# Audio tower: gated experts of a batch and delta projections in one stage, and solutions kept in 64-column tiles

## The chip, the cores and the metric

One core of a Trainium2 chip runs the whole kernel as one program. The time is the device time of an execution in microseconds (us). Three runs of the kernel before took 1882.38, 1885.52 and 1891.4 us; the median is 1885.52.

## What is computed

Two layers over `h`, 8 batches of 750 rows of 128 numbers. The part that the change touches is the end of the first layer and the second layer's attention:

```python
h = h + L0_ffn(layernorm(h))        # a gated expert per batch
    scores = softmax(mean(x, axis=1) @ Wg + bg); idx = argmax(scores); gate = scores[idx]
    y = gate * (x @ We[idx] + be[idx])
h = h + L1_attn(layernorm(h))       # delta rule, 8 heads of 16
    q, k, v = x @ Wq, x @ Wk, x @ Wv;  beta = sigmoid(x @ Wb);  q, k normalized by head
    for t in range(L):
        u_t = beta_t * (v_t - k_t S);  S = S + k_t^T u_t;  o_t = q_t S
    out = (layernorm(o) * g + b) @ Wo
h = h + L1_ffn(layernorm(h))        # 64 experts, 2 per row, 240 slots each
```

All is in float32, but for one-hot and counting matrices (bf16).

## The kernel before, in words

The kernel is a chain of stages. Each stage is a block in which the five engines run their own instruction lists and meet by semaphores; at its end (class `Memory`, line 63) all engines meet at a barrier and the stage's buffers and semaphores are freed. `h` stays in SBUF as 48 tiles of 125 rows, 6 tiles for each batch. The stages in order: convolution, layer norm scalars, head vectors, attention, layer norm scalars "ln2", `expert_of_batch`, layer norm scalars "ln3", `delta_projections`, `triangular_coefficients`, `delta_rule`, `finish`, `experts`, `combine`.

**Layer norm scalars** (L229). VectorE turns the statistics of all 48 tiles into mean and variance, ScalarE takes the square root, VectorE the inverse and one refinement step.

**`expert_of_batch`** (L767). GpSimd fills two DRAM tensors with zeros (14 MB, 12 transfers, L810) while the others work. Two batches at a time VectorE normalizes (L761), TensorE transposes (L832), ScalarE copies out and sums (L868). The scores of all batches give the gates and the index of each batch's expert (L904 to L921), gates first, index after. SyncE then reads eight indices one after another and issues for each a load of the expert's weights `w_sel` (64 KB) and of its bias row `b_sel` (L821, L823); everyone waits for all sixteen transfers (`picked`, 32 * B, L844 and L923). VectorE scales all of `w_sel` by the gates (L925), TensorE spreads the bias rows over partitions (L846), ScalarE scales them (L881). Then for each batch: ScalarE copies the transposed input (L889), TensorE multiplies 6 tiles (L857), VectorE adds the bias to `h` (L934), adds the product (L939) and takes the statistics (L944).

**`delta_projections`** (L957), one batch at a time. TensorE's list for a batch: keys and queries of 6 tiles (L1035), transposes of the batch before's normalized keys and queries (L1020), first half of the rates (L1027), values (L1043), second half of the rates (L1027), transposes of the next batch's normalized input (L1010). ScalarE's: squares (L1087), keys out (L1072), root of the norms (L1092), queries out (L1072), both rates (L1081), next input out (L1065). VectorE's: normalize the next batch (L761), sum the squares (L1119), reciprocal (L1123), scale keys and queries (L1129), values out (L1137), add a bias row to `h` (L1143). SyncE stores the keys to DRAM (L996). VectorE makes that bias row (`ln_b @ Wo`) at the start (L1148, L1150).

**`delta_rule`** (L1325) walks 75 chunks of 10 columns. GpSimd copies keys and values of a chunk into a ring (L1403, L1404) and writes the solution `u` of the chunk before back over the values (L1412, `u_all = v_all`, L1327).

**`finish`** (L1578). The 750 columns of a batch are tiles of 30 and then 12 times 60 columns (L1572), taken in 7 groups g of one or two tiles (L1573). A written-out list of turns orders every engine; a turn works on three batches at once. With b the turn's number:

- batch b: `from_state` (L1715), `dots` (L1700, key by query products), `mask` (VectorE, L1928), `weigh` (L1727), group by group; `dots` of a group waits for the mask of the group before;
- batch p = b - 1: outputs turned (L1742) and their statistics (L1939), projection (L1751), residual (L1956), statistics, normalized rows (ScalarE, L1872), the rows transposed (`x_turned`, L1764) and copied out (`x_kept`, L1858), a second copy of the rows (`second_rows`, L1878);
- batch pp = b - 2: `scores` (L1773), `chosen` (L1974 to L1982), `marked` (L1986), `counted` (L1997 to L2003), `ranks` (L1781), `ranked` (L2008), `placed` (L2015 to L2026), after which GpSimd writes the rows to their slots with 12 indirect DMAs (L1664).

The solutions of batch b + 1 are turned from columns to rows by products with the identity (`u_turned`, L1685), 13 of them, one per tile of 60 columns, placed at partitions 0 and 64; ScalarE copies them out (L1837).

The order within a turn, VectorE's part:

```python
mask(b, g)                      # each g
g == 0: chosen(pp)
g == 1: o_statistics(p, 0); marked(pp)
g == 2: o_statistics(p, 1); variance(p); counted(pp)
g == 3: inverse_root(p, 0); residual(p, 0)
g == 4: residual(p, 1); h_statistics(p); variance(p)
g == 5: inverse_root(p, 1); shifted(p); ranked(pp)
g == 6: placed(pp)
```

## Time and profile before

| | |
|---|---|
| median of three runs | 1885.52 us |
| the profiled execution, own time | 1894.9 us |
| its span, first to last instruction | 1893.1 us |
| mean granted TensorE clock | 0.739 |
| busy: TensorE, VectorE, ScalarE, GpSimd | 74%, 53%, 49%, 22% |

Read the shares with care: they are means over stages with different limits. The work is a chain of stages with barriers, so a stage's length counts in full, and inside a stage the question is which wait ends last. Matmul records show busy time as pipelined work, so TensorE at 74% is not TensorE at its peak. The granted clock is given as a share of full speed: 0.50 is the lower of its two levels (1.2 GHz), 1.00 the higher (2.4 GHz).

### The profile page before, as it was taken

How to read it: one execution, taken by the hardware profiler on the slowest of the kernel's cores; microseconds unless marked ns; L12 is line 12 of the kernel's file. 1: busy time of each engine (PE TensorE's matmuls, PEld its weight loads, DVE VectorE, ACT ScalarE, POOL GpSimd, SP SyncE). 2: the span in 40 equal slices, each digit the busy share in tenths (PEclk: the TensorE clock that was granted, in tenths of full speed). 3: DMA queues.
4: the chain of work that ended last, by engine and by line, in shares of the span. 5: the costliest groups of instructions: out<-in, count | busy, mean ns of one | idle time of the engine just before them, and what ended most of it. 6: DMA issues, size and time to landing. Idle time of an engine off the chain costs nothing. (4 is left out here: it accounts for less than half of the span.)

```text
span 1893.1 us, 54568 instructions
## 1 busy us (share of the span) xinstructions
PE 1397.2 (74%) x16680; PEld 952.1 (50%) x16680; DVE 1005.8 (53%) x4272; ACT 922.6 (49%) x2423; POOL 420.6 (22%) x575
## 2 busy tenths in 40 slices
PE   8655499999996347745647999998877740899990
PEld 4343134443443245523336777776555530899990
DVE  1378323333334266559957999885556660233333
ACT  1143399999995213452323444443222220777760
POOL 0032200000001000035611111111054544355550
PEclk9876599999998568877755555555656555899995
DMA  3012533333330700113342332331011113876747
GB/s 77 4 49 98 103 50 50 49 49 49 49 49 21 288 7 25 32 54 152 167 167 69 88 88 76 80 88 29 2 29 26 31 27 125 246 206 208 209 128 200
DMA packets 152213, 167.79 MB, mean 89 GB/s; under 512 B 47855, under 2 KB 128957, under 8 KB 150206
## 3 DMA queue, kind: packets, MB, share of 16 engines
q1 hardware_dynamic: 132390, 133.98, 26.5%
q0 software_dynamic: 13504, 26.54, 4.4%
q10 hardware_dynamic: 6232, 6.14, 1.3%
q8 instruction: 50, 0.82, 0.2%
q14 instruction: 37, 0.30, 0.1%
HBM read 101.67 MB, written 66.53 MB: 89 GB/s over the span
## 5 line engine op out<-in xcount | busy, mean ns | idle before, releaser
L652 ACT ACTIVATE att_e<-tower_banks,att_guard 125x750 f32<-125x750 f32 x384 | 336.8, 882 | 31.9 <-PE tower_banks L567 29.0
L567 PE MATMUL tower_banks<-att_piece_b,att_piece_a 96*125 96x375 bf16 x768 | 208.1, 355 | 19.6 <-issue 8.0
L567 PEld LDWEIGHTS tower_banks<-att_piece_b,att_piece_a 96*125 96x125 bf16 x768 | 76.0, 137 | 177.5 <-ACT att_e L652 167.8
L581 PE MATMUL tower_banks<-att_e,att_values 125*32 125x375 f32 x1536 | 163.0, 496 | 0.0
L2127 POOL DMA_INDIRECT result_rows<-experts_y,experts_index x128 | 127.9, 999 | 133.5 <-DVE experts_y L2250 111.2
L1664 POOL DMA_INDIRECT slot_rows<-finish_rows,finish_slot_in x96 | 114.8, 1195 | 168.6 <-issue 97.2
L1210 POOL TENSOR_TENSOR coef_products<-delta_values_k_all 128x675 f32 (+8 forms) x72 | 77.4, 1090 | 258.4 <-PEq L1218 196.2
L1442 PE MATMUL tower_banks<-delta_kv,delta_state 32*32 32x10 f32 x4800 | 112.3, 204 | 24.9 <-ACT delta_state L1488 10.8
L2205 ACT ACTIVATE experts_inner<-tower_banks,routing_b 128x240 f32<-128x240 f32 x256 | 105.8, 461 | 46.4 <-PE tower_banks L2160 46.3
L1224 PE MATMUL tower_banks<-coef_products,tower_block_sum 128*128 128x504 f32 (+5 forms) x192 | 81.4, 577 | 63.6 <-ACTq L1262 45.7
L2160 PE MATMUL tower_banks<-experts_xT,experts_w_chunks 128*128 128x240 f32 x512 | 117.8, 374 | 13.3 <-issue 12.6
L1478 ACT ACTIVATE delta_coupling<-tower_banks 128x20 f32<-128x20 f32 x150 | 30.9, 206 | 194.6 <-DVE delta_prod L1539 194.6
L1488 ACT ACTIVATE delta_state<-tower_banks,delta_masks 128x32 f32<-128x32 f32 x596 | 122.1, 291 | 2.2 <-PE tower_banks L1453 2.2
L2168 PE MATMUL tower_banks<-routing_w,experts_inner 128*120 128x128 f32 x1024 | 122.3, 273 | 0.0
L712 DVE COPY att_values<-attention_values_n 125x64 f32 (+1 forms) x96 | 18.7, 195 | 194.2 <-ACT att_e L652 187.6
L1442 PEld LDWEIGHTS tower_banks<-delta_kv,delta_state 32*32 32x32 f32 x4800 | 97.9, 144 | 45.1 <-issue 35.2
L2168 PEld LDWEIGHTS tower_banks<-routing_w,experts_inner 128*120 128x120 f32 x1024 | 116.3, 183 | 0.0
L1453 PE MATMUL tower_banks<-delta_u_rows,delta_k_rows 26*32 26x64 f32 x2400 | 99.1, 307 | 7.6 <-DVE delta_u_rows L1550 5.2
L2160 PEld LDWEIGHTS tower_banks<-experts_xT,experts_w_chunks 128*128 128x128 f32 x512 | 94.4, 195 | 19.4 <-issue 12.9
L2197 ACT ACTIVATE experts_w_chunks<-routing_w 128x512 f32<-128x512 f32 x64 | 72.1, 1126 | 58.2 <-DMA routing_b<-moe_b 57.3
L1434 PE MATMUL tower_banks<-delta_kv,tower_ident 128*128 128x40 f32 x300 | 96.9, 423 | 2.9 <-issue 2.9
L1224 PEld LDWEIGHTS tower_banks<-coef_products,tower_block_sum 128*128 128x128 f32 x192 | 44.7, 260 | 100.3 <-ACTq L1262 63.5
(259 smaller groups left out, 2606.3 us busy)
## 6 DMA issues: line engine op xcount, KB each, us to landing
routing_w<-moe_w SPq DMA_DIRECT2D x128, 256.0 KB
chunk_coefficients<-coef_out SPq DMA_DIRECT2D x8, 2812.5 KB, 8.3
delta_coef<-chunk_coefficients SPq DMA_DIRECT2D x25, 900.0 KB, 5.1
delta_k_rows<-key_rows SPq DMA_DIRECT2D x600, 5.0 KB
head_pieces<-heads_pieces SPq DMA_DIRECT2D x8, 1125.0 KB, 5.3
att_piece_a<-head_pieces SPq DMA_DIRECT2D x96, 93.8 KB
att_piece_b<-head_pieces SPq DMA_DIRECT2D x96, 93.8 KB
slot_rows<-expert_of_batch_zeros POOLq DMA_DIRECT2D x6, 1290.0 KB, 12.2
```

What stands on the lines that cost most here:

```text
L567: mm = nc.tensor.matmul(psum[2 * (q % 2) + half][0:TT, 0:HALF], piece_a[:, g, q, j * TT:(j + 1) * TT], piece_b[:, g, q, half * HALF:(half ...
L581: mm = nc.tensor.matmul(psum[4 + half][32 * q:32 * q + 32, 0:HALF], values[0:TT, s % EBUFS, q, :, :].rearrange("p a f -> p (a f)"), e[0:TT ...
L652: nc.scalar.activation(e[0:TT, s % EBUFS, q, :].rearrange("p (a t) -> p a t", a=2), psum_banks[0:TT, 2 * (q % 2):2 * (q % 2) + 2, 0:HALF], ...
L1224: nc.tensor.matmul(psum[n % RING][:, 0:(hi - lo) * width], block_sum[:], products[:, d % 3, lo * width:hi * width], start=True, stop=True) ...
L1442: mm = nc.tensor.matmul(psum[2 * x + bank][rows, C * b:C * (b + 1)], state[rows, b, :], kv[rows, u, b, 0:C], start=False, stop=True, skip_ ...
L1453: mm = nc.tensor.matmul(state_bank(x, part)[32 * w:32 * w + 32, :], k_rows[rows, u, x * BS // 2 + part, :], u_rows[rows, u, x, part, 0:64] ...
L1488: ins = nc.scalar.activation(state[:, lo:lo + BS // 2, F * head:F * head + F], state_bank(x, part).rearrange("p (b k) -> p b k", k=32)[:, ...
L1664: nc.gpsimd.indirect_dma_start(slots_dram, bass.IndirectOffsetOnAxis(slot_in[0:TT, b % FRESH, a, t:t + 1], 0), rows[0:TT, b % FRESH, a, t, ...
L2127: nc.gpsimd.indirect_dma_start(pairs_dram, bass.IndirectOffsetOnAxis(index[0:HP, u, k:k + 1], 0), y[0:HP, u, k, :], None, bounds_check=B * ...
L2160: nc.tensor.matmul(psum[j][:, 0:SLOTS], w1_chunks[:, u % 2, j, :], xT[:, u % 2, :], start=True, stop=True).then_inc(s["inner_psum"], 1)
L2168: mm = nc.tensor.matmul(psum[6 + u % 2][0:HP, k * D:(k + 1) * D], inner[:, u % 2, j, k * HP:(k + 1) * HP], w2[:, u, j, :], start=(j == 0), ...
L2205: nc.scalar.activation(inner[:, u % 2, j, :], psum[j][:, 0:SLOTS], ACT.Gelu, bias=b1[:, bass.ds(e, 1), j:j + 1].rearrange("p o j -> p (o j ...
```

## The change

1. `expert_of_batch`, the stage "ln3" and `delta_projections` become one stage, `expert_and_projections`.
2. The index of the expert is computed before the gates. Each of the 16 transfers has its own semaphore, and `b_sel` is loaded broadcast to 128 partitions. GpSimd, batch by batch, scales the weights and the bias and adds the bias to `h`; at the end it adds the second bias row too. ScalarE's copy of the transposed input, TensorE's spreading of the bias rows, and VectorE's two bias additions go.
3. The product of the expert for batch b + 2 stands at the end of TensorE's list for batch b; VectorE adds it, takes statistics and moments of batch b + 1 at the start of its list for batch b, and computes that batch's own layer norm scalars between the sum of squares and the reciprocal. ScalarE normalizes (6 activations with scale and bias) between the two rates.
4. `delta_rule` writes `u` into a buffer of its own, `u_all`, of 13 tiles of 64 columns: two margin columns on either side of 60, zeroed at the start by GpSimd.
5. `finish` turns the solutions with 7 transposes of 64 or 128 columns. `dots` of the first group takes 8 products in place of 4, masks and weighing work on rows with the margin.
6. `finish` changes its order: half of `x_turned`, `x_kept` and `second_rows` move to the next turn, `projected(p, 1)` gets a bank of its own, `chosen`, `marked`, `counted`, `ranks` come later, `ranked` and `placed` in the next turn at g = 0.

The diff, cut to its core:

```diff
+            def _(pool):                       # expert_and_projections
...
+                pool.wait_ge(s["gates_kept"], 1)
+                for b in range(B):
+                    pool.wait_ge(w_picked[b], 16)
+                    nc.gpsimd.tensor_tensor(w_sel[:, b, :], w_sel[:, b, :], gates[:, b:b + 1].broadcast_to([128, D]), ALU.mult
+                                            ).then_inc(s["w_gated"], 1)
+                    pool.wait_ge(b_picked[b], 16)
+                    nc.gpsimd.tensor_tensor(b_sel[:, b, :], b_sel[:, b, :], gates[:, b:b + 1].broadcast_to([128, D]), ALU.mult
+                                            ).then_inc(s["b_gated"], 1)
+                    pool.wait_ge(s["b_gated"], b + 1)
+                    rows = h[0:TT, b * NT:(b + 1) * NT, :]
+                    nc.gpsimd.tensor_tensor(rows, rows, b_sel[0:TT, b:b + 1, :].broadcast_to([TT, NT, D]), ALU.add
+                                            ).then_inc(s["bias_added"], 1)
+                pool.wait_ge(s["bias_ready"], 1)
+                for b in range(B):
+                    pool.wait_ge(s["xn_ready"], NT * (b + 1))
+                    nc.gpsimd.tensor_tensor(rows, rows, bwo[0:TT, :].unsqueeze(1).broadcast_to([TT, NT, D]), ALU.add
+                                            ).then_inc(s["biased"], 1)
...
+                def body(b, earlier, follows, after_next):     # TensorE
...
+                    if after_next:
+                        pe.wait_ge(s["v_taken"], b + 1)
+                        weighed(b + 2)
...
                     act.wait_ge(s["kq_psum"], b + 1)           # ScalarE
...
+                    if follows:
+                        root(b + 1)
...
                     rates(b, 0)
+                    if follows:
+                        normalized(b + 1)
                     rates(b, 1)
...
+                    if follows:                                # VectorE
+                        residual(b + 1, y_chain)
                     dve.wait_ge(s["sq_ready"], b + 1)
...
                     dve.sem_inc(s["norm_sq"], 1)
+                    if follows:
+                        scalars(b + 1, y_chain)
                     dve.wait_ge(s["norm_ready"], b + 1)
...
-                    nc.vector.tensor_tensor(rows, rows, bwo[0:TT, :].unsqueeze(1).broadcast_to([TT, NT, D]), ALU.add
-                                            ).then_inc(s["biased"], 1)
...
-                        for r, i in PAIRS_OF_TILES[g]:
-                            lo, n = filled(g, r, i)
-                            mm = nc.tensor.matmul(psum[TURNED][r:r + n, (g % 4) * D:(g % 4 + 1) * D],
-                                                  u_all[:, b, lo:lo + n], ident[:], start=True, stop=True)
+                        lo, n = (0, 64) if g == 0 else (64 * PAIRS_OF_TILES[g][0][1], 128)
+                        mm = nc.tensor.transpose(psum[TURNED][0:n, (g % 4) * D:(g % 4 + 1) * D], u_all[:, b, lo:lo + n], ident[:])
...
+                        if g == 0 and older:                   # TensorE
+                            x_turned(pp, 1)
+                            scores(pp)
                         if g == 0 and last:
                             o_turned(p, 0)
-                        if g == 0 and older:
-                            scores(pp)
...
-                        if g == 3 and older:
-                            ranks(pp)
+                        if g == 6 and older:
+                            ranks(pp)
...
                     if last:                                   # ScalarE
                         o_kept(p)
+                    if older:
+                        x_kept(pp, 0)
+                        x_kept(pp, 1)
+                        second_rows(pp)
...
+                        if g == 0 and oldest:                  # VectorE
+                            ranked(old)
+                            placed(old)
+                        if g == 1 and last:
+                            o_statistics(p, 0)
+                        if g == 1 and older:
+                            chosen(pp)
...
                         if g == 2 and older:
+                            marked(pp)
...
+                        if g == 5 and older:
+                            counted(pp)
```

`expert_and_projections` begins with the same loop over pairs of batches as before; `old` is turn - 3, and VectorE has one turn more.

## Rows read from the trace of the kernel before

**Rows 1.** Windows: length; busy PE, PEld, DVE, ACT, POOL; clock; DMA share; GB/s.

```profile
708.70:813.50 104.80, 77.22 (x298) 53.41 (x298) 61.48 (x106) 40.67 (x94) 0.00 (x0) 0.83 0.11 30
1299.00:1591.00 292.00, 182.92 (x3778) 136.68 (x3778) 155.72 (x622) 66.03 (x185) 119.97 (x105) 0.57 0.10 24
```

**Rows 2.** Timeline around the loads of the experts: start, length, engine, line, operation, idle before.

```profile
637.66 0.38 SPq L821 DMA_DIRECT2D expert_of_batch_w_sel<-moe_we  x1
638.23 1.01 SPq L823 DMA_DIRECT2D expert_of_batch_b_sel<-moe_be  x1
...
655.34 0.27 SPq L823 DMA_DIRECT2D expert_of_batch_b_sel<-moe_be  x1
656.70 1.23 DVE L925 TENSOR_TENSOR expert_of_batch_w_sel<-expert_of_batch_w_sel,expert_of_batch_gates 128x1024 f32<-128x1024 f32 x1 [20.39 <-DMA expert_of_batch_b_sel<-moe_be]
```

**Rows 3.** Windows of 4 us while the zeros are written, and the zeros' transfers.

```profile
645.00:649.00 4.00, 0.00 (x0) 0.00 (x0) 0.00 (x0) 0.00 (x0) 0.00 (x0) 0.50 0.69 259
...
DMA to landing us min/median/max: 5.3/20.2/31.2
```

**Rows 4.** Timeline of the projections: first transposes, keys and queries of batches 0, 2, 7.

```profile
706.17 1.51 PE L1010 MATMUL tower_banks<-tower_ident,proj_xn 125*128 125x125 f32 x6 [14.04 <-DMA proj_w_b<-wb]
...
708.72 5.35 PE L1035 MATMUL tower_banks<-proj_w_kq,proj_xnT 128*125 128x256 f32 x12 [0.61 <-ACT proj_xnT L1065]
...
733.05 2.86 PE L1035 MATMUL tower_banks<-proj_w_kq,proj_xnT 128*125 128x256 f32 x12 [0.95 <-ACT proj_xnT L1065]
...
795.96 4.21 PE L1035 MATMUL tower_banks<-proj_w_kq,proj_xnT 128*125 128x256 f32 x11 [0.95 <-ACT proj_xnT L1065]
```

**Rows 5.** Timeline of VectorE in the projections of batch 2.

```profile
737.55 1.75 DVE L1119 TENSOR_REDUCE proj_norm<-proj_sq 125x96 f32<-125x1536 f32 x1 [1.64 <-ACT proj_sq L1087]
739.71 0.75 DVE L1123 RECIPROCAL proj_norm<-proj_norm 125x96 f32<-125x96 f32 x1 [0.41 <-ACT proj_norm L1092]
...
742.82 1.00 DVE L1137 COPY delta_values_v_all<-tower_banks 128x380 f32 x2 [0.27 <-DVE proj_kqn L1129]
```

**Rows 6.** Timeline: the expert's product at either clock, and VectorE's addition of it.

```profile
677.07 1.57 PE L857 MATMUL tower_banks<-expert_of_batch_w_sel,expert_of_batch_xT 128*125 x12 [1.41 <-ACT expert_of_batch_xT L889]
678.78 1.02 DVE L939 TENSOR_TENSOR tower_h<-tower_h,tower_banks 125x384 f32 x2
...
689.21 2.92 PE L857 MATMUL tower_banks<-expert_of_batch_w_sel,expert_of_batch_xT 128*125 x12 [2.21 <-ACT expert_of_batch_xT L889]
```

**Rows 7.** Timeline of `finish`: six-column scalars, statistics and the normalized rows.

```profile
1545.70 1.26 DVE L1964 BATCH_NORM_STATS2 tower_stats<-tower_h 125x6 f32<-125x128 f32 x6
...
1548.20 0.19 DVE L1949 RECIPROCAL tower_rstd<-finish_tmp 125x6 f32<-125x6 f32 x1 [0.33 <-ACT finish_tmp L1864]
...
1494.50 2.41 ACT L1872 ACTIVATE finish_rows<-tower_h,finish_shift,tower_rstd 125x128 f32<-125x128 f32 x6
```

**Rows 8.** GpSimd's products; VectorE's normalizing in `expert_of_batch`, ns min/median/max.

```profile
L1210 POOL TENSOR_TENSOR coef_products<-delta_values_k_all 128x600 f32 x8 | 13.4, 1677 | 0.0
...
L761 DVE TENSOR_SCALAR expert_of_batch_xn<-tower_h,tower_mean,tower_rstd x48: 327/342/1869, 609.6 to 628.7; 125x128 f32 x48
```

**Rows 9.** Timeline of one turn of `finish`, its stalls and its two ends.

```profile
1468.49 0.20 ACT L1848 ACTIVATE finish_oT<-tower_banks 128x30 f32<-128x30 f32 x1
1469.46 0.62 PE L1715 MATMUL tower_banks<-delta_values_q_all,delta_values_snaps 32*32 32x60 f32 x16 [2.16 <-ACT finish_oT L1851]
...
1476.99 0.70 PE L1700 MATMUL tower_banks<-finish_qm,delta_values_k_all 32*64 32x120 f32 x16 [2.11 <-DVE finish_pm L1928]
...
1490.05 1.97 PE L1685 MATMUL tower_banks<-tower_ident,delta_values_v_all 128*64 128x128 f32 x14
...
1496.33 0.34 PE L1700 MATMUL tower_banks<-finish_qm,delta_values_k_all 32*64 32x60 f32 x8 [2.37 <-DVE finish_pm L1928]
...
1499.03 0.20 ACT L1848 ACTIVATE finish_oT<-tower_banks 128x30 f32<-128x30 f32 x1
```

**Rows 10.** Timeline of VectorE at the start of `delta_rule`.

```profile
975.47 0.32 DVE L1539 TENSOR_TENSOR delta_prod<-delta_coef,tower_banks 128x50 f32<-128x50 f32 x2 [4.16 <-DMA delta_coef<-chunk_coefficients]
```

More of the change, by code:

```diff
@@ L11 @@
 from concourse import mybir
+from itertools import product as both_loops
 from contextlib import ExitStack
@@ L802, in expert_of_batch, with batches, own @@
                  for dram in (slots_dram, pairs_dram)]
+        def batches(eng, body):
+            body(0, False, True, True)
+            with eng.Fori(1, B - 2) as b:
+                body(b, True, True, True)
+            body(B - 2, True, True, False)
+            body(B - 1, True, False, False)
+        def own(b):
+            return bass.ds(b * NT, NT)
         with nc.Block() as block:
@@ new lines, in _, with root, normalized @@
+                act.wait_ge(s["exp_in"], 1)
+                nc.scalar.activation(picks[:], scores[:], ACT.Exp).then_inc(s["exp_out"], 1)
+                def root(b):
+                    act.wait_ge(s["var_ready"], b + 1)
+                    nc.scalar.activation(tmp[0:TT, own(b)], var[0:TT, own(b)], ACT.Sqrt).then_inc(s["root_ready"], 1)
+                def normalized(b):
+                    act.wait_ge(s["shift_ready"], b + 1)
+                    if b is not first_batch:
+                        act.wait_ge(s["xnT_psum"], b)
+                    for t in range(NT):
+                        col = b * NT + t
+                        nc.scalar.activation(xn[0:TT, t, :], h[0:TT, bass.ds(col, 1), :].rearrange("p o d -> p (o d)"), ACT.Identity,
+                                             bias=shift[0:TT, bass.ds(col, 1)], scale=rstd[0:TT, bass.ds(col, 1)]
+                                             ).then_inc(s["xn_ready"], 1)
@@ L1381, in _, with body @@
                 sp.wait_ge(zeroed, 2)
-                def body(c, u, first, turn, half, uses, bank, tile):
+                def body(c, u, first, turn, half, uses, bank, tile, behind):
                     if u == 0:
@@ L1399, in _, with body @@
             def _(pool):
-                def body(c, u, first, turn, half, uses, bank, tile):
+                def body(c, u, first, turn, half, uses, bank, tile, behind):
                     if not isinstance(c, int):
@@ L1456, in add_updates, with body @@
                         mm.then_inc(s_psum[x], 1)
-                def body(c, u, first, turn, half, uses, bank, tile):
+                def body(c, u, first, turn, half, uses, bank, tile, behind):
                     residuals(c, u, 0, bank)
@@ L1492, in new_state, with body @@
                         ins.then_inc(s_ready[x], 1)
-                def body(c, u, first, turn, half, uses, bank, tile):
+                def body(c, u, first, turn, half, uses, bank, tile, behind):
                     keep_rest(c, 0, bank)
@@ L1516, in _, with body @@
                 dve.sem_inc(coef_free, 2)
-                def body(c, u, first, turn, k_half, uses, bank, tile):
+                def body(c, u, first, turn, k_half, uses, bank, tile, behind):
                     for x in range(STREAMS):
@@ L2027, in placed @@
                     dve.sem_inc(s["slots_ready"], 1)
-                for turn in range(B + 2):
-                    b, p, pp = turn, turn - 1, turn - 2
-                    now, last, older = b < B, 0 <= p < B, 0 <= pp < B
+                for turn in range(B + 3):
+                    b, p, pp, old = turn, turn - 1, turn - 2, turn - 3
+                    now, last, older, oldest = b < B, 0 <= p < B, 0 <= pp < B, 0 <= old < B
                     for g in range(NG):
```

509 lines of the change are left out of this document (240 added, 269 removed).

## The prediction, made before the change was timed

> **What bounds the kernel now.** I read the windows of the stages first, since the stages are a chain with barriers. The projections last 104.8 us with TensorE 74% busy at a granted clock of 0.83; `finish` lasts 292 us with TensorE 63% and VectorE 53% busy at 0.57, so mostly at the lower level [rows 1]. Neither has an engine that is always busy: each is a loop of hand-overs, so I next read one period of each loop in the timeline and looked in brackets for who ended each wait. The page's chain of waits ends in `combine` and says nothing here. Everything is summed against the profiled execution, 1894.9 us (span 1893.1); the median of the runs, 1885.52, lies 0.5% lower, and I subtract the same microseconds from it. About 0.5%, 9.4 us, is what a measurement can tell from no change.
>
> **A. The end of the gates up to the first keys: -50.9.** Before, all sixteen loads are awaited: the last bias row is issued at 655.34, VectorE has idled 20.39 us when it goes on at 656.70 [rows 2], and the first keys and queries start at 708.72 [rows 4]; between them lie the experts of eight batches, a stage of layer norm scalars and a load of weights. The change needs one batch for it. Step by step: the first bias row's issue ends at 638.23 + 1.01 = 639.24 [rows 2]; it lands while zeros are still written (share 0.69 of the DMA engines, and their quickest transfer took 5.3 us [rows 3]); I take 5.3, so 644.5. GpSimd scales bias and weights and adds the bias: 768 elements at 1677/600 ns [rows 8] is 2.1, the two gatings about 0.6, starts 0.2: 647.4. VectorE adds the product (1.02 [rows 6]); statistics 1.26, moments and root, to 2.5 us; six short ones at about 0.21 (0.19 [rows 7]), 1.25: 652.65 with the starts. ScalarE normalizes in 2.41 [rows 7]: 655.2 rounded up for its start. Transposes and copy-out, 708.72 - 706.17 = 2.55 [rows 4]: 657.8. The stage is then 50.9 us ahead. Bounds: landing in 1.4 us gives -54.8; loads that come only with the end of the zeros, about 649, give -46.2. The index ahead of the gates lets SyncE issue earlier, but the loads sit in the zeros' traffic, so I take 0. VectorE's scaling of the weights (1.23 [rows 2]) and two bias additions per batch go; they are inside the difference.
>
> **B. The batch loop: +18.2.** Before, from keys of batch 0 to those of batch 7 is (795.96 - 708.72)/7 = 12.46 us a batch [rows 4]. The new loop closes through VectorE. Keys to the sum of squares: 737.55 - 733.05 = 4.5 at the high clock [rows 4, 5], some 1.4 more where keys take 4.2 in place of 2.86 [rows 4]. Sum of squares to values out: 743.82 - 737.55 = 6.27 [rows 5]; the own scalars, six at 0.21, 1.25 and a start, come in it and replace the 0.41 wait for the root [rows 5]: 7.2. Then TensorE issues the product of batch b + 2, of which 1.4 to 2.6 (1.57 or 2.92 less its tail [rows 6]) stands before the next keys, with a hand-over of 0.2. That makes 13.3 at the high clock, 15.9 at the low, against 10.7 and 13.3 for the same path before: +2.6 a batch, seven times. Beside this: residual and statistics of b + 1 on VectorE (2.04 + 1.26 and moments, 3.8) stand ahead of the sum of squares, covered by keys and squares (4.5); without cover they would cost what is over, and at the high clock 0 to 1. ScalarE's 2.41 of normalizing between the rates is covered by TensorE's values and second rates; without cover it would come in whole. GpSimd's second bias waits for `xn` and is awaited by nobody before the stage's end: its last one hides beside the last batch's keys and values. SyncE's key store keeps its place. Bounds: +9 (product hidden, cover holds) to +32 (both lengths exposed by half).
>
> **C. `finish`: -30.9.** The turn shown lasts 1499.03 - 1468.49 = 30.54 us, and the others from the third on lie within 0.5 of it. TensorE waits in it 2.16 for the outputs, because ScalarE first does `x_kept` and the second rows of p; 2.11 for a mask that stands behind `chosen`; 2.37 for the last mask behind `inverse_root` and `ranked` [rows 9]. Walking the new order at the low clock: 1.9 of the 2.16 goes (both copies now stand behind the outputs), and 2.0 of the 2.11. Solutions: 26 products, 14 of them in 1.97 [rows 9], become 7 transposes; 19 less at 0.14 is 2.7, of which I take 1.5, since `dots` at g = 0 has four more at 0.70/16 each and masks grow by the margin. What comes back is about 1.65: `ranked` and `placed`, some 3.3 us of VectorE, now run at g = 0, half beside `from_state` and `dots`, and `counted` at g = 5 takes some of what `ranked` frees there. Net -3.75 a turn, five full turns, -18.8; prologue with the transposes -1.5; turns 0 to 2 -1.0, 0 and -3; turn 7, -4.0, and the tail, where the last batches' indirect DMAs on GpSimd follow one another and set the end, -2.6: -30.9 in all. Bounds -12 (only TensorE's own part and one stall go) to -38 (all three stalls go).
>
> The clock: it stands low in `finish`, 0.57 over the stage [rows 1]. The Trainium skill, "TensorE: Matmul & The Clock Gate", Part 4: PE-mode transpose, says that transposes do not count as busy for the gate; by it the 7 transposes would leave the clock down and the sum unchanged at low clock, and the rise after the old products would go. My walk is at the low level for the whole turn, so the sum stands either way.
>
> **D. `delta_rule`: 0.** VectorE's first work waits 4.16 us for the coefficients [rows 10], and GpSimd's zeroing of the margins lies beside that; without this cover it costs about 1.2. `u_all` of its own changes an address only.
>
> **E. GpSimd beside VectorE: +3.** There are now 16 passes over `h` of 2.1 us on GpSimd beside VectorE's loop. The only row in which the two meet: normalizing took 1.87 us in place of 0.34, once, beside GpSimd's first memset [rows 8], while the other 47 ran at their usual length. I take two such meetings, +3; bounds 0 and +24 (16 times 1.5).
>
> The Trainium skill, "SBUF — State Buffer", section "SBUF: two separate sides", has an exclusive lock: a VectorE instruction with two SBUF inputs and a GpSimd one that reads SBUF block each other for the whole instruction. That speaks against the change; it is what the rival on contention would give at worst.
>
> **Sum:** -50.9 + 18.2 - 30.9 + 0 + 3 = -60.6, rounded: 1885.5 - 60.5 = 1825.0 (1834 for an execution like the one profiled).
>
> **Rivals.**
> 1. `finish` hardly shortens: VectorE with 155.7 us in 292 [rows 1] is not full, but its list in a turn is in order; if masks still end last, the turn stays near 29.5 and C is -8. For: VectorE's work is the same, only its place moves. Against: two stalls have named causes that are moved [rows 9]. 1885.5 - 37.7, about 1847.
> 2. Contention at its upper bound: GpSimd's passes hold VectorE each time, +24 in place of +3: 1846. For: the 1.87 [rows 8]. Against: one in 48, and VectorE's residual reads PSUM.
> 3. A denser loop keeps the higher clock: B +5.9 in place of 18.2 (0.84 a batch), `finish` 9 better: 1804. For: keys took 2.86 and 5.35 within one stage [rows 4]. Against: 0.57 over `finish` [rows 1].
> 4. The other side, one mechanism: in `finish`, what is put before masks delays each turn. `ranked` with `placed` (3.3) at g = 0, `chosen` (1.9) at g = 1 and `counted` (1.7) at g = 5 stand ahead of masks, and TensorE's next `dots` waits for the mask, as it does now 2.11 and 2.37 [rows 9]. If all 6.9 falls on the path and no old stall vanishes: +48 in seven turns, in place of -30.9: 1825 + 79, about 1904, slower. It decides from +29.6 in `finish`, 4.2 us a turn. Against: the same work stands in the old list too.
>
> That the change doesn't do what it says has one place: the loads still come together. They are issued 1.8 us and more apart and all awaited singly; even with all late, A is -46.2, inside the range.
>
> **How the numbers follow.** Forecast case 0.50; rival 1 0.17; rival 2 0.13; rival 3 0.15; rival 4 0.05, of it 0.03 beyond +0.5% and 0.02 within. Faster by over 0.5%: 0.95, same 0.02, slower 0.03. The forecast's own range is 1812 to 1839 (B and C vary most, not all at once). For 8 in 10, it reaches to just below rival 3 and over rivals 1 and 2 with A's late bound: 1798 to 1854.
>
> **What would show it.** First keys about 51 us earlier against the end of the fill, at 657 to 662, and a VectorE wait for one load instead of 20.39. Intervals of keys 14.7 to 15.5 instead of 12.46, with a wait of TensorE for `v_taken`; at 13.3 rival 3. In `finish`, `oT` copies 26.8 apart; the waits 2.16 and 2.11 gone; at 29.5 rival 1, above 34 rival 4. VectorE's and GpSimd's tensor operations of the loop at 1.7 to 2.1 us (rival 2: over 3). I am wrong if the loop's waits end on GpSimd's bias, if ScalarE's list becomes the longest, or if a stage that the diff leaves alone changes by more than 3 us.

## The result and the profile after

The kernel after takes 1833.2 us (median of 4 runs, 1829.4 to 1834.26), the kernel before 1885.99 beside it (4 runs, 1882.38 to 1891.4). The ratio is 0.9724, 95% interval 0.9705 to 0.9743: 52.8 us faster by the medians, where 60.5 had been forecast. The profiled execution took 1833.2 us, its span is 1831.4; against that of before (1893.1) this is 61.7 less. That the two differences are not the same is taken up below, with the second profile of the kernel before.

From the timelines of both kernels I take the times of a few marks (first picked weights, keys and queries of each batch, first product of the coefficients, first copy of `delta_rule`, first masked queries of `finish`, first copy of the outputs `oT` of each turn, first load of `experts`) and subtract. All in us:

| stretch | before | after | difference | forecast |
|---|---|---|---|---|
| start of ln2 to first keys | 103.5 | 58.2 | -45.2 | A -50.9, E +3 |
| keys of batch 0 to keys of batch 7 | 87.2 | 103.9 | +16.7 | B +18.2 |
| keys of batch 7 to `finish`, with coefficients and `delta_rule` | 505.2 | 505.6 | +0.4 | D 0 |
| `finish` to first copy of outputs | 21.6 | 18.5 | -3.1 | -1.5 |
| seven turns of `finish` | 206.1 | 178.1 | -28.0 | -26.8 |
| last outputs to first load of `experts` | 67.0 | 67.2 | +0.1 | -2.6 |
| all that stands ahead of ln2 and behind `finish` | 902.5 | 899.9 | -2.6 | 0 |

First the windows, which answer to [rows 1]: the batch loop from the first keys, and `finish` (length; busy PE, PEld, DVE, ACT, POOL; clock; DMA share; GB/s).

```profile
662.20:784.90 122.70, 85.63 (x370) 62.02 (x370) 72.44 (x192) 57.72 (x144) 18.81 (x13) 0.85 0.09 26
1271.70:1531.00 259.30, 174.88 (x3690) 126.50 (x3690) 157.94 (x622) 67.47 (x185) 117.97 (x105) 0.55 0.11 27
```

Of the 32.7 us by which the window of `finish` is shorter, TensorE's busy time gives 8.0 (174.9 against 182.9); VectorE's is 2.2 longer than before. The rest, some 25 us, is TensorE waiting less. The clock did not rise (0.55 against 0.57).

The front, as in [rows 2] and [rows 6]: the timeline from the first load to the first keys, first GpSimd's rows, then VectorE's, last TensorE's.

```profile
643.10 0.39 POOL L850 TENSOR_TENSOR mix_w_sel<-mix_w_sel,mix_gates 128x128 f32<-128x128 f32 x1 [26.06 <-DMA mix_w_sel<-moe_we]
645.75 0.40 POOL L853 TENSOR_TENSOR mix_b_sel<-mix_b_sel,mix_gates 128x128 f32<-128x128 f32 x1 [2.26 <-DMA mix_b_sel<-moe_be]
646.23 1.80 POOL L857 TENSOR_TENSOR tower_h<-tower_h,mix_b_sel 125x768 f32<-125x768 f32 x1
...
649.27 1.81 POOL L857 TENSOR_TENSOR tower_h<-tower_h,mix_b_sel 125x768 f32<-125x768 f32 x1
...
651.89 1.80 POOL L857 TENSOR_TENSOR tower_h<-tower_h,mix_b_sel 125x768 f32<-125x768 f32 x1
...
654.48 1.82 POOL L857 TENSOR_TENSOR tower_h<-tower_h,mix_b_sel 125x768 f32<-125x768 f32 x1
...
648.06 1.02 DVE L1110 TENSOR_TENSOR tower_h<-tower_h,tower_banks 125x384 f32<-125x384 f32 x2 [11.82 <-POOL tower_h L857]
649.23 1.26 DVE L1115 BATCH_NORM_STATS2 tower_stats<-tower_h 125x6 f32<-125x128 f32 x6
650.52 0.59 DVE L213 TENSOR_TENSOR tower_mean<-tower_stats 125x6 f32<-125x6 f32 x1
...
652.02 1.69 DVE L219 SCALAR_TENSOR_TENSOR mix_var<-mix_tmp,mix_var 125x6 f32<-125x6 f32 x1
...
654.67 1.66 DVE L226 TENSOR_SCALAR mix_tmp<-mix_tmp 125x6 f32<-125x6 f32 x1
...
662.23 5.48 PE L957 MATMUL tower_banks<-mix_w_kq,mix_xnT 128*125 128x256 f32 x12 [0.95 <-ACT mix_xnT L1023]
```

VectorE's wait of 20.39 for sixteen loads is now one of 11.82 for GpSimd's first bias. But two instructions on six columns take 1.69 and 1.66 us in place of some 0.2, and each ends within 0.03 us of the end of a GpSimd pass over `h`: 652.02 + 1.69 = 653.71 against 651.89 + 1.80 = 653.69, and 654.67 + 1.66 = 656.33 against 656.30. The six batch statistics of 649.23 run beside the pass of 649.27 and take their usual 1.26.

The loop: TensorE, from keys to keys at the high clock, and VectorE's two rows that set it (answers to [rows 4, 5]).

```profile
726.11 2.75 PE L957 MATMUL tower_banks<-mix_w_kq,mix_xnT 128*125 128x256 f32 x12
...
736.72 0.86 PE L930 MATMUL tower_banks<-tower_ident,mix_xn 125*128 125x125 f32 x6 [1.41 <-ACT mix_xn L1016]
738.37 1.57 PE L921 MATMUL tower_banks<-mix_w_sel,mix_xgT 128*125 128x128 f32 x12 [0.79 <-DVEq L1158]
739.78 2.75 PE L957 MATMUL tower_banks<-mix_w_kq,mix_xnT 128*125 128x256 f32 x12
...
730.73 1.75 DVE L1134 TENSOR_REDUCE mix_norm<-mix_sq 125x96 f32<-125x1536 f32 x1
...
737.25 1.00 DVE L1155 COPY delta_values_v_all<-tower_banks 128x380 f32 x2 [0.26 <-DVE mix_kqn L1147]
```

4.62 us to the sum of squares, 7.52 to the end of the values, 0.12 of hand-over, 1.41 of the product of b + 2: 13.67. The intervals from keys to keys are 17.0, 15.8, 16.4, 14.7, 13.7, 13.7 and 12.7; the granted clock in them was 0.70, 0.82, 0.81, 0.86, 1.00, 1.00 and 0.88. So a batch with part of its time at the lower level takes 1 to 3 us more, and the last one, behind which no product follows, 1.0 less. TensorE's wait of 0.79 ahead of the product ends with VectorE's list (DVEq in the bracket is VectorE's sequencer).

`finish`: ScalarE at the boundary of two turns, and what TensorE still waits for in the turn from 1389.63 to 1416.29 (answers to [rows 9]).

```profile
1389.63 0.17 ACT L1875 ACTIVATE finish_oT<-tower_banks 128x30 f32<-128x30 f32 x1
...
1390.77 0.48 ACT L1885 ACTIVATE finish_xT<-tower_banks 128x375 f32<-128x375 f32 x1 [0.25 <-PE tower_banks L1788]
1393.14 0.48 ACT L1885 ACTIVATE finish_xT<-tower_banks 128x375 f32<-128x375 f32 x1 [1.89 <-PE tower_banks L1788]
1393.52 0.84 ACT L1905 ACTIVATE finish_rows<-finish_rows 125x768 f32<-125x768 f32 x1
...
1416.29 0.17 ACT L1875 ACTIVATE finish_oT<-tower_banks 128x30 f32<-128x30 f32 x1
...
1399.75 0.71 PE L1723 MATMUL tower_banks<-finish_qm,delta_values_k_all 32*64 32x120 f32 x16 [0.23 <-DVE finish_pm L1957]
1404.10 0.70 PE L1723 MATMUL tower_banks<-finish_qm,delta_values_k_all 32*64 32x120 f32 x16 [0.93 <-DVE finish_pm L1957]
...
1411.13 0.46 PE L1723 MATMUL tower_banks<-finish_qm,delta_values_k_all 32*64 32x120 f32 x16 [1.56 <-DVE finish_pm L1957]
...
1414.91 0.45 PE L1723 MATMUL tower_banks<-finish_qm,delta_values_k_all 32*32 32x60 f32 x16 [2.04 <-DVE finish_pm L1957]
```

The turn is 26.66 us long, 3.88 less than the turn of [rows 9]. The waits of 2.16 for the outputs and of 2.11 for the mask behind `chosen` are gone or nearly so (0.23); that of the last mask stays, 2.04 against 2.37; others grew, to 0.93 and 1.56. All named waits of TensorE in the turn sum to 4.8 us, against 8.2 in the turn before, so they make 3.4 of the 3.9.

### The profile page after: what moved, and what is told of

It reads as the page before. It is cut to its first block and busy times, and to the rows that moved or that the text cites. A ratio compares the mean times of both kernels' runs of the same rounds, so it can differ in the third digit from the quotient of the medians.

```text
span 1831.4 us, 54402 instructions
## 1 busy us (share of the span) xinstructions
PE 1383.4 (76%) x16588; PEld 939.2 (51%) x16588; DVE 1000.5 (55%) x4299; ACT 934.1 (51%) x2462; POOL 459.4 (25%) x610
## 5 line engine op out<-in xcount | busy, mean ns | idle before, releaser
L1688 POOL DMA_INDIRECT slot_rows<-finish_rows,finish_slot_in x96 | 114.5, 1193 | 138.4 <-ACT finish_rows L1905 107.5
L1461 PEld LDWEIGHTS tower_banks<-delta_kv,delta_state 32*32 32x32 f32 x4800 | 97.8, 144 | 45.2 <-issue 35.1
L2189 PEld LDWEIGHTS tower_banks<-experts_xT,experts_w_chunks 128*128 128x128 f32 x512 | 94.4, 195 | 19.2 <-issue 12.7
## 6 DMA issues: line engine op xcount, KB each, us to landing
slot_rows<-mix_zeros POOLq DMA_DIRECT2D x6, 1290.0 KB, 12.5
```

The source lines that it names most:

```text
L1461: mm = nc.tensor.matmul(psum[2 * x + bank][rows, C * b:C * (b + 1)], state[rows, b, :], kv[rows, u, b, 0:C], start=False, stop=True, skip_ ...
L1688: nc.gpsimd.indirect_dma_start(slots_dram, bass.IndirectOffsetOnAxis(slot_in[0:TT, b % FRESH, a, t:t + 1], 0), rows[0:TT, b % FRESH, a, t, ...
L2189: nc.tensor.matmul(psum[j][:, 0:SLOTS], w1_chunks[:, u % 2, j, :], xT[:, u % 2, :], start=True, stop=True).then_inc(s["inner_psum"], 1)
```

## The experiments

Twelve kernels ran. Beside each ratio to the kernel before stands its 95% interval; the kernel before once more and the two single moves undone ran once each and have none. Stage lengths come from one profiled execution of each kernel, by the same marks as in the table: "first keys after" counts from the start of ln2, the loop goes from the keys of batch 0 to those of batch 7, the prologue from the start of `finish` to the first copy of outputs, the seven turns from the first to the last such copy, and the tail from there to the first load of `experts`.

### The kernel before, once more

No edit.

> The kernel before, profiled once more, unchanged. Its first profiled execution took 1894.9 us, 9 above the median of its runs, and the sum of the prediction was made against it: by stages the kernel after is 61.7 us shorter, by medians 52.8. Theory: the 9 us lie in stages whose TensorE clock varies from one execution to the next, so this execution is near 1886 and one or more stages before or behind the change are shorter by 9 in sum, while the turn of finish stays 30.5 us and the interval from keys to keys 12.5. Rival: the stages that the change touches vary themselves, the turn of finish by 0.5 us or more or the projections by over 3 us; then part of the gain read from one pair of traces is chance.

1884.7 us, span 1882.9. Ahead of ln2 604.4 (605.2 the first time), first keys after 103.6 (103.5), batch loop 81.3 (87.2), from the last keys to the coefficients 17.0 (18.6), seven turns 203.5 (206.1), the rest of `finish` 0.5 longer. The batch loop alone holds 5.9 of the 10.2 us: its intervals were 11.5, 13.3, 12.2, 10.7, 10.7, 10.7, 12.3, where the first execution had no 10.7 at all. The clock goes with it: the granted clock was 0.99 to 1.00 in the three intervals of 10.7, and 0.76 to 0.87 in all the others of both executions. So the theory holds in its first half (the span varies by some 9 us), and the rival in its second: a stretch that the change touches varies by 6 us, and the gain read from the first pair of traces is too large by that. Against this second trace the kernel after is 51.5 us shorter, not 61.7.

### Each half of the change alone

`e1_merge_only` has `delta_rule` and `finish` of before, `e2_finish_only` the three stages of before in front of the new two (its edit against the kernel after, cut to the calls):

```diff
-                expert_and_projections(nc, io, h, ...)
+        expert_of_batch(...); layernorm_scalars(nc, "ln3", ...)
+                delta_projections(...)
```

> The merged stage of the change alone; delta_rule and finish are those of the kernel before. Theory (the parts add up): from the two traces, first keys 45.2 us earlier, batch loop 16.7 longer, so 1886 - 28.5 = about 1857, ratio 0.985; finish keeps its turn of 30.5 us. Rival: part of what the merging wins is given back later, since GpSimd's zero filling or a colder TensorE meets coefficients: above 1865.

> Only delta_rule with its own buffer for the solutions and the new finish; expert_of_batch, the scalars ln3 and delta_projections are those of before. Theory (the parts add up): finish 31.0 us shorter, delta_rule 0.4 longer: 1886 - 30.6 = about 1855, ratio 0.984, turn 26.7 us. Rival: the turn depends on the state in which the stages before leave the clock: turn over 28 us and time above 1865.

Merging alone: 1862.27 us, ratio 0.9884 (0.9862 to 0.9905); first keys after 58.3, loop 103.5, seven turns 204.8. `finish` alone: 1852.64, ratio 0.9823 (0.9799 to 0.9847), near the 1855 of its theory; seven turns 176.2, loop 78.9. The product of the ratios is 0.971, the whole change 0.9724: the halves add up, and nothing is given back between them. Merging came out 5 us worse than expected and under the rival's bound. The reason is in this pair too: with `finish` alone, the old projections ran their loop in 78.9 us. Against 78.9 to 81.3 the new loop is 22 to 25 longer, not 16.7, and merging wins 45.2 - 23.5, about 22. The new loop took 103.5 to 104.5 in six of the seven traces that leave it and the front as they are, and 107.5 in the other (`e10_rows_first`).

### The order of the turns, and the transposes

`e3_old_order` is the kernel after with tiles and transposes, but the banks and the order of before; `e4_products` keeps the new order and goes back to products:

```diff
-                        lo, n = (0, 64) if g == 0 else (64 * PAIRS_OF_TILES[g][0][1], 128)
-                        mm = nc.tensor.transpose(psum[TURNED][0:n, ...], u_all[:, b, lo:lo + n], ident[:])
+                        for r, i in PAIRS_OF_TILES[g]:
+                            mm = nc.tensor.matmul(psum[TURNED][r:r + 64, ...], u_all[:, b, 64 * i:64 * i + 64], ident[:], ...)
```

> The kernel after, but finish keeps the 64-column tiles and transposes and goes back to the order of turns of the kernel before, with its banks. My sum put 1.5 us a turn on the transposes and 2.25 on the order. Theory: turn 29.0 us, so 1833 + 7 x 2.3 = about 1850. Rival 1: the order is the whole gain, transposes bring nothing: turn 30.5, 1861. Rival 2: the transposes are the whole gain, because TensorE's list is what bounds the turn: turn under 27.5, below 1840.

> The kernel after with its new order of turns, but the solutions turned by 13 products with the identity, as before, in place of 7 transposes (layout of the tiles unchanged). With the old order the transposes had brought nothing per turn (204.9 us for seven turns against 203.5 to 206.1). Theory: the turn is not bound by TensorE's list here either, so seven turns stay within 3 us of 178.1 and the time near 1833. Rival: the new order has taken the waits out and TensorE's own work now bounds, so the 1.5 us of my sum shows here: seven turns 188, time about 1843.

Old order: 1860.54 us, ratio 0.9872 (0.9848 to 0.9896), seven turns 204.9 as in the kernel before (203.5 to 206.1). Its turn has the old waits back, with transposes in it:

```profile
1404.90 0.62 PE L1736 MATMUL tower_banks<-delta_values_q_all,delta_values_snaps 32*32 32x60 f32 x16 [2.12 <-ACT finish_oT L1872]
...
1412.81 0.70 PE L1721 MATMUL tower_banks<-finish_qm,delta_values_k_all 32*64 32x120 f32 x16 [2.48 <-DVE finish_pm L1950]
...
1431.12 0.45 PE L1721 MATMUL tower_banks<-finish_qm,delta_values_k_all 32*32 32x60 f32 x16 [2.24 <-DVE finish_pm L1950]
```

Rival 1 of that run is right: in the old order the transposes bring a turn nothing, and with them in place the new order brings 26.8 us in seven turns. The transposes bring only the prologue (19.2 against 21.6). Products in the new order: 1828.99 us, ratio 0.9707 (0.9682 to 0.9731), not told apart from the kernel after; the prologue is 21.4, seven turns are 173.5, if anything shorter than the 175.8 to 179.6 of the kernels with transposes. The theory (within 3 us of 178.1) is missed by 1.6, and the rival (188) is refuted. The fourth interval in windows of the same columns as above, first of the kernel after, then of the one with products:

```profile
1362.97:1389.63 26.66, 22.00 (x463) 16.10 (x461) 19.58 (x78) 8.30 (x24) 14.50 (x13) 0.56 0.14 33
```

```profile
1360.68:1385.23 24.55, 19.68 (x482) 14.35 (x480) 19.26 (x78) 8.30 (x24) 14.80 (x13) 0.71 0.15 35
```

19 records more, yet 2.3 us less of busy time, at 0.71 and not 0.56. This pair is the widest, and the ranges overlap. Over the five turns in which solutions are turned the clock with products was 0.59 to 0.71 (0.61, 0.59, 0.71, 0.63, 0.71). With transposes in the new order it was 0.50 to 0.64 in eight of nine traces and reached 0.71 once, in `e5_gpsimd_held`, in a turn of 24.85 us. In the middle turns of the old order it was 0.61 with products and 0.56 with transposes, and in the last turn, which has neither, 0.56 with either kernel. The Trainium skill, "TensorE: Matmul & The Clock Gate", Part 4: PE-mode transpose, says that a transpose does not count as busy for the clock gate; these rows agree in their direction. That what the transposes save in instructions comes back as clock is my reading of them; no run shows it apart from the rest.

### Two of the moves, undone one at a time

```diff
+                    if older:                                 # e10_rows_first, ScalarE
+                        x_kept(pp, 0)
+                        second_rows(pp)
                     if last:
                         o_kept(p)
                     if older:
-                        x_kept(pp, 0)
                         x_kept(pp, 1)
-                        second_rows(pp)
...
+                        if g == 1 and older:                  # e11_chosen_first, VectorE
...
+                            chosen(pp)
                        if now:
                            mask(b, g)
```

> The kernel after, but ScalarE copies the second rows (0.84 us) and half of the transposed rows (0.48) before the outputs, as the old order did with 1.8 us. My sum: the copies ahead of the outputs cost a turn their own length, here 1.3: seven turns 178 + 6 x 1.3 = 186. Rival: TensorE's wait for the outputs is hidden by work in its list: no more than 2 us in all.

> The kernel after, but VectorE computes chosen (1.9 us) ahead of the mask of group 1 and not behind it. My sum: this costs a turn 2.0, as the wait of 2.11 in the turn before shows: seven turns 178 + 6 x 2 = 190. Rival: the later masks wait for chosen in any place, and VectorE makes up for it by the end of the turn: under 182.

Copies ahead of the outputs: 1854.62 us, seven turns 196.4, 18.3 more than in the kernel after: 2.6 a turn in place of 1.3. Another 3.6 of the 21.4 us by which this run is slower lies in the loop (107.5), which the edit does not touch. ScalarE does not only spend the 1.3: it first waits 1.04 for the transposes that stand in TensorE's list behind the last weighing, and TensorE then waits 2.11 for the outputs.

```profile
1402.36 0.48 ACT L1885 ACTIVATE finish_xT<-tower_banks 128x375 f32<-128x375 f32 x1 [1.04 <-PE tower_banks L1788]
1402.74 0.83 ACT L1905 ACTIVATE finish_rows<-finish_rows 125x768 f32<-125x768 f32 x1
1403.47 0.19 ACT L1875 ACTIVATE finish_oT<-tower_banks 128x30 f32<-128x30 f32 x1
```

`chosen` first: 1837.69, seven turns 182.4, some 0.7 a turn and not 2.0. The bound of the rival, 182, is missed by 0.4, but the reading is its: a mask delayed at g = 1 is mostly made up by the end of the turn. So of the 3.8 us that a turn lost, some 2.6 go with the place of two copies on ScalarE and some 0.7 with that of `chosen`. The other moves (the bank of its own, the half of `x_turned`, `counted`, `ranked` and `placed`) were not undone singly.

### GpSimd beside VectorE

```diff
+                    if b == 1:
+                        pool.wait_ge(s["shift_ready"], 1)
                     pool.wait_ge(b_picked[b], 16)
```

> The kernel after, but GpSimd gates the bias and adds it to h for batches 1 to 7 only when the layer norm scalars of batch 0 are ready. In the trace after, four small VectorE instructions ahead of the first keys took 1.66 to 1.81 us in place of 0.17 to 0.6, each while a GpSimd pass over h ran. Theory (GpSimd blocks VectorE): the two on the path, 1.69 and 1.66, fall to 0.2, first keys 3.0 us earlier (55.3 after the start of the scalars, not 58.25), unless the passes then meet the first two batches instead. Rival: the long ones have another cause (waits for their own results), first keys stay at 58.2.

1827.72 us, ratio 0.968 (0.9651 to 0.9709), which just overlaps the interval of the kernel after (0.9705 to 0.9743). First keys after 54.1: 4.2 earlier. The same instructions as above, now with no pass beside them:

```profile
650.43 0.17 DVE L219 SCALAR_TENSOR_TENSOR mix_var<-mix_tmp,mix_var 125x6 f32<-125x6 f32 x1
...
651.55 0.17 DVE L226 TENSOR_SCALAR mix_tmp<-mix_tmp 125x6 f32<-125x6 f32 x1
```

The blocking is shown: 0.17 alone, up to 1.8 beside a pass. The held passes meet batch 1 (658.08, 1.70; 665.92, 1.66), the loop is 1.2 longer, and 3.0 of the gain remain. The Trainium skill, "SBUF — State Buffer", section "SBUF: two separate sides", has this exclusive lock for two SBUF inputs or a VectorE mode that uses both ports. The trace agrees: the 1.70 has two SBUF inputs. The 1.66 is a `TENSOR_SCALAR` with one input, which would have to be in such a mode; no run here shows the mode. VectorE's addition with one input from PSUM, beside a pass (657.25 in the kernel after), took its usual 1.02.

### The zeros ahead of the experts' loads

```diff
+                fill(0)                          # six transfers
                 pool.wait_ge(s["gates_kept"], 1)
                 for b in range(B): ...           # weights and biases of the experts
+                fill(1)                          # the other six
```

> The kernel after, but GpSimd issues six of the twelve zero transfers only behind its eight biases. The first weights and bias took 7.4 us and more from issue to use, while the zeros were written. Theory: the loads wait for the zeros, so with these out of the way first keys come 5 to 6 us earlier (about 52.5), and nothing is given back, since the rest of the zeros is written beside the loop: 1828. Rival 1: a load of a row to 128 partitions takes this long by itself: under 1.5 us gained. Rival 2: the later zeros slow the key stores or GpSimd's second bias: loop over 106 us.

1821.83 us, ratio 0.9655 (0.963 to 0.9681). First keys after 50.4: 7.8 earlier. The first bias row is in use 2.6 us behind its issue (8.3 in the kernel after), its issue takes 0.34 and not 1.45, and the picking of the experts is 0.6 earlier; these are 7.4 of the 7.8. The loop stays (104.8). The theory holds, with more than it asked for.

### Values first

```diff
+                    (v_psum, two copies, v_taken)    # VectorE, ahead of the reciprocal
                     dve.wait_ge(s["norm_ready"], b + 1)
...
+                    if after_next:                   # TensorE
+                        pe.wait_ge(s["v_taken"], b + 1)
+                        weighed(b + 2)
                     if follows:
                         x_turned(b + 1)
```

The two copies of the values are gone from their old place behind the scaling, so this run makes two moves at once, one on each engine.

> The kernel after, but VectorE copies the values out before it scales keys and queries, and TensorE runs the product of batch b + 2 before the transposes of batch b + 1. Theory (the product stands on the path between transposes and keys, as my sum had it): keys follow the copy of the transposed input, 1.4 to 2.7 us a batch less for six batches; scaling ends 1.0 later but is waited for only behind the next keys: loop 103.9 - 12 = 92, time about 1821. Rival: ScalarE's list (squares, keys, queries, rates, normalizing) or the statistics of b + 1 take its place at once: loop over 100.

1820.1 us, ratio 0.9664 (0.9632 to 0.9696); loop 90.7, 13.2 less, its intervals 12.2 to 12.6 behind the first. The product does stand on the path in the kernel after, as the prediction had it, and need not. But that is the smaller part of the gain: where the granted clock is 1.00 in both traces (the fifth and sixth interval), an interval falls from 13.7 to 12.6, by 1.1 us. In the second to fourth interval the clock is 1.00 here and was 0.81 to 0.86, and these three give 9.4 of the 13.2. The theory's 12 us for six batches were met by luck: it had the product alone, at 1.4 to 2.7 a batch. What of the two moves lets the clock rise was not tested.

### The tail, and four edits together

In `e8_tail`, batch 6 is counted, ranked and placed in the turn behind the last batch ahead of the projection of batch 7:

```diff
+                        if g == 2 and pp == B - 2:
+                            marked(pp); counted(pp)
                         if g == 2 and last:
                             o_statistics(p, 1); variance(p)
+                        if g == 2 and pp == B - 2:
+                            ranked(pp); placed(pp)
```

> The kernel after, but in the turn behind the last batch batch 6 is counted, ranked and placed before VectorE goes on with batch 7 (ranks ahead of the projection of batch 7). The tail of finish, from the last outputs copied to the first load of experts, is 67.0 us before and 67.2 after, where my sum had 2.6 to win. Theory: its length is two batches of indirect DMAs (19 us each) behind the placing of batch 6, which stands 24 us after the outputs because placing moved a turn back; 6 to 8 us earlier it shortens the tail until batch 7 is placed: tail 61, time 1827. Rival: batch 7's own chain ends later by what is put ahead of it, and its placing becomes the start of the end: tail over 65.

> The kernel after with four edits: GpSimd held back for batch 0, six zero transfers late, values copied first, tail placed early. Theory (each is on its own stretch): -4.2 and -7.8 to the first keys, of which some may be the same microseconds, loop -13.2, tail -6: about 1802 to 1805, ratio to before 0.957. Rival: GpSimd's held passes now meet VectorE in the shorter loop and hold up the second or third batch: over 1809.

Tail: 1833.29 us, ratio 0.972 (0.9697 to 0.9744), tail 65.9 and not 61. The rival has the size (over 65) and not the cause, for the end is not set by batch 7. GpSimd goes from batch to batch without a pause here (lines left out are its further DMAs):

```profile
1475.96 1.19 POOL L1688 DMA_INDIRECT slot_rows<-finish_rows,finish_slot_in  x1 [8.33 <-ACT finish_rows L1909]
...
1495.11 1.19 POOL L1688 DMA_INDIRECT slot_rows<-finish_rows,finish_slot_in  x1 [0.92 <-POOL finish_rows L1681]
...
1514.51 1.19 POOL L1688 DMA_INDIRECT slot_rows<-finish_rows,finish_slot_in  x1 [1.15 <-issue]
```

The end is three batches of 19 us behind the second rows of batch 5, not two behind batch 6. The same rows of the kernel before (first line: batch 5, second: batch 6) and of the kernel after show why the shorter turn leaves the tail as it was:

```profile
1528.54 1.19 POOL L1664 DMA_INDIRECT slot_rows<-finish_rows,finish_slot_in  x1 [11.47 <-DVEq L2027]
...
1553.82 1.19 POOL L1664 DMA_INDIRECT slot_rows<-finish_rows,finish_slot_in  x1 [7.37 <-DVEq L2027]
```

```profile
1472.72 1.19 POOL L1688 DMA_INDIRECT slot_rows<-finish_rows,finish_slot_in  x1 [8.35 <-ACT finish_rows L1905]
...
1493.80 1.19 POOL L1688 DMA_INDIRECT slot_rows<-finish_rows,finish_slot_in  x1 [3.10 <-DVEq L2057]
```

Before, batch 5 starts 0.3 us ahead of the last copy of outputs (1528.82); after, 4.3 behind it (1468.39), since the change put the second rows behind the outputs. The pause between batches 5 and 6 falls from 7.4 to 3.1. The two cancel.

All four: 1818.48 us, ratio 0.9636 (0.9613 to 0.9659), where 1802 to 1805 was expected; the rival is right on the size; its cause, passes that meet VectorE, is not what the trace shows. First keys after 46.8 as it should be, but the loop is 101.7 and not 90.7, with an interval of 20.0:

```profile
662.68 3.21 POOL L846 DMA_DIRECT2D result_rows<-mix_zeros  x6
...
685.18 1.89 DVE L1157 TENSOR_TENSOR mix_kqn<-tower_banks,mix_norm 125x512 f32<-125x512 f32 x3 [7.98 <-SPq L896]
```

VectorE waits 7.98 us for SyncE, whose store of the first batch's keys stands in the transfers behind six late fills of zeros (median 10.7 us to landing; the DMA share is 0.94 from 670 to 680). With late zeros alone the same store made VectorE wait 0.70 us. VectorE wanted its buffer at the same distance behind the issue of the store, 12.1 us here and 12.5 there, so the faster loop is not what brings the wait out. What differs is where the fills lie: their issue begins 2.4 us ahead of the store here, 8.9 there, and VectorE goes on 20.1 us behind the issue of the store, not 13.2. Holding GpSimd back has moved the late fills towards the store, by 4.8 us counted from ln2, while the first keys came 3.6 earlier. So two edits that each won alone cost 8 of the 11 us together. This is read from the traces; the four edits with the hold or the late zeros left out, or with the last six fills behind the loop, were not run. By its interval the result is not told apart from that of values first alone (0.9632 to 0.9696) or of late zeros alone (0.963 to 0.9681).

## Why the prediction came out as it did

- **A, right in kind, 5.7 short.** Forecast 657.8 - 605.2 = 52.6 from ln2 to the first keys, measured 58.2. Loads: the first bias row took 8.3 us from its issue to GpSimd's first use, not 5.3 (+3.0, of which 0.5 came back since the index was ready earlier); late zeros show that this is their traffic. GpSimd 2.3 in place of 2.9. VectorE 9.0 in place of 5.25: that is the blocking. My choice of the zeros' quickest landing for the load was the wrong end. Without the blocking, as in `e5_gpsimd_held`, the stretch would be 1.5 short; with it, -45.2 lies just outside my bounds for A (-54.8 to -46.2), and only E's +3 brings the two together to within 2.7.
- **E, the right size by luck of place.** +3 had been taken for the whole stage; two meetings in the front alone cost 3.0 (1.69 and 1.66 for 0.17 each), 4.2 came out with the hold, and the loop itself shows almost none.
- **B, right in its path, too small against a typical execution.** The cycle that I summed, 13.3 us, is 13.67 in the trace, link by link. What was mis-sized is the term subtracted: I priced +2.6 a batch at either clock, against 12.46 from one execution, and others have 11.6 (81.3/7) and 11.3 (78.9/7). At equal clock, 1.00, the step is 13.67 - 10.7 = 3.0 a batch; with the last interval, 12.7 against 10.7, that makes some 20 of the +22 to +25. The rest I read as clock: the new loop has four intervals at 0.70 to 0.86 ahead of its first at 1.00, the old one in its second trace three. The bounds (+9 to +32) hold it.
- **C, right in sum, wrong in parts.** -31.0 against -30.9. But the transposes were worth 0 a turn and not 1.5, and 2.4 to 3.1 in the prologue and not 1.5 (one trace each; prologues with transposes ran from 17.4 to 19.3, with products from 20.9 to 21.6); the order gave 3.8 a turn and not 2.25; the tail 0 and not 2.6. Errors of opposite sign met, and that the sum agrees to 0.1 is luck. The turns of the kernel before were also read too evenly: the last lasts 29.8, 0.75 less than the one shown.
- **D, right**: +0.4 over 505 us, where the second trace of the kernel before is 1.6 off the first. The three memsets took 0.7 us (939.65 to 940.38) under VectorE's wait of 4.27 for the coefficients; no row of the prediction gave the 1.2 that it names for them.
- **The median.** "I subtract the same microseconds": this is the step that cost most of the 7.7 us between the forecast difference (60.5) and the measured one (52.8). The profiled execution of before was 9 us above its median, and a good part of that lay in the very loop that the change rebuilds. The stages sum to -61.7 by the first pair of traces and to -51.5 by the second; the medians give -52.8.
- **Rivals.** None decided. In `finish` masks still end TensorE's last wait of a turn, as rival 1 says, and yet the turn fell to 26.7. Contention is real as a mechanism and worth 4, not 24. The denser loop that keeps the higher clock was not seen in the kernel after, but values first shows it. Rival 4 failed: with `chosen` ahead of a mask a turn lost some 0.7 and not the 1.9 of `chosen`.

## What to carry to other kernels

When a stage's length varies from run to run, profile the old kernel twice before pricing what replaces it; one long execution put 9 us of chance into a sum of 61. In a hand-written order of turns, look first for what an in-order engine does just ahead of a result that another engine waits for: here two copies on ScalarE, put back ahead of the outputs, cost 18 us in seven turns, more than all the removed instructions were worth. And two edits that each win alone can meet: late zeros cost nothing in the loop by themselves, but once another edit had moved them next to a store, that store held VectorE up by 8 us.

## What the runs showed of the hardware

VectorE instructions on 6 columns took 1.66 to 1.81 us in place of 0.17 while GpSimd's addition of 768 elements a partition ran, and ended with it; batch statistics beside such a pass were not lengthened. TensorE's granted clock over a turn of `finish` was 0.50 to 0.71 with 7 transposes (new order, turns two to six; above 0.64 in one turn of 45) and 0.59 to 0.71 with 13 products in their place. A 64 KB load took 8.3 us from issue to use while the DMA engines moved 413 GB/s, and 2.6 while they moved 82. A 375 KB store held its buffer 20.1 us when 6 MB of fills had begun 2.4 us ahead of it, and 13.2 when they had begun 8.9 ahead.
